# One stage folded into another and three pieces of work moved ahead, in a two-layer decoder with routed experts

## What was changed

Four things are done.

1. The combination moves into the block of `experts_1`. The one-hots of the first 8 sequences are built on VectorE after each piece of the last expert and kept in the even experts' weight memory, which is free by then. The expert outputs are laid out by sequence, so that TensorE transposes them where they are, without GpSimd's copy.
2. In the first expert ScalarE rounds the pieces one step earlier, and GpSimd splits piece 7 ahead of the last sequence's one-hots; VectorE takes that sequence's ranks one step earlier.
3. The routing of layer 0's second to last sequence moves from `experts_0` to the end of `context_attention_0`, with the steps around it reordered; in `experts_0` the plan is made ahead of the shared expert's products.
4. The first two contexts are loaded during `self_attention_1`, and the first is normalised there. At the start of `context_attention_1` ScalarE rounds and GpSimd subtracts the key half of the weights alone, VectorE does the value half, and TensorE waits for them only at the first key product.

```diff
 # 3: end of context_attention_0, TensorE
-            shared.up(pe, 0, 0)
-            pe.wait_ge(pT_ready, 2 * B * UNITS - 1)
-            transposes(UNITS - 1, 1)
-            side("inverse", end, B, None)
+            transposes(UNITS - 1, 1, 0)
+            side("inverse_gate", end, B, 1)
+            values(B * UNITS - 1, 1, UNITS - 1)
...
-            side("gate", end + 3, B, 1)
+            side("gate", end + 3, B + 1, 0)
 # 3: start of experts_0, TensorE and VectorE
-            dispatch.gate(pe, B - 1, 1).then_inc(gate_mm, 1)
-            up(0)
-            pe.wait_ge(dispatch.logits_taken, B)
             dispatch.gate(pe, B, 0).then_inc(gate_mm, 1)
...
-            for q in (B - 1, B):
-                gated(q)
+            dve.wait_ge(gate_mm, 1)
+            dispatch.biased(dve, B)
+            dispatch.place_rows(dve, B - 1, 1)
 # 4: self_attention_1
+        @block.sync
+        def _(sp):
+            for u in range(2):
+                entry.load(sp, u, u)
...
+                if i == B - 3:
+                    entry.statistics(dve, 0, 0)
+                if i == B - 2:
+                    entry.rows(dve, 0, 0)
 # 4: start of context_attention_1: GpSimd, ScalarE, VectorE, TensorE
-            pool.wait_ge(kv_rounded, 1)
-            nc.gpsimd.tensor_tensor(kv_low[:, :, :], w.kv[:, :, :], kv_high[:, :, :].bitcast(F32), ALU.subtract).then_inc(kv_split, 1)
+            pool.wait_ge(kv_rounded, 2)
+            nc.gpsimd.tensor_tensor(kv_low[:, :, 0:512], w.kv[:, :, 0:512], kv_high[:, :, 0:512].bitcast(F32), ALU.subtract).then_inc(kv_split, 1)
-            nc.scalar.copy(kv_high[:, :, :], w.kv[:, :, :]).then_inc(kv_rounded, 1)
+            nc.scalar.copy(kv_high[:, :, 0:512], w.kv[:, :, 0:512]).then_inc(kv_rounded, 2)
+            nc.vector.tensor_copy(kv_high[:, :, 512:1024], w.kv[:, :, 512:1024]).then_inc(values_rounded, 1)
+            dve.wait_ge(values_rounded, 1)
+            nc.vector.tensor_tensor(kv_low[:, :, 512:1024], w.kv[:, :, 512:1024], kv_high[:, :, 512:1024].bitcast(F32),
+                                    ALU.subtract).then_inc(kv_split, 1)
+                        if first(i + 1):
+                            pe.wait_ge(kv_split, 2)
-            pe.wait_ge(kv_split, 1)
 # 2: experts_1, first expert: GpSimd, ScalarE, VectorE
                 split_piece(0, 6)
+                split_piece(0, 7)
                 dispatch.one_hot(pool, LAST, (slots_mm, 2))
-                split_piece(0, 7)
...
+                    if half == 1 and j >= 3:
+                        act.wait_ge(piece_used, s - 2)
+                        round_piece(0, j + AHEAD - 1)
...
-                    if half == 1 and j >= 2:
+                    if s == 2 * NJ - 1:
                         round_piece(0, j + AHEAD)
...
-                    if s == 5:
+                    if s == 4:
                         take_ranks(LAST, 1)
 # 1: experts_1, VectorE, at the end of each step of the last expert
+                        if is_last and u == 1:
+                            one_hot(j)
...
                 take_outputs(E1 - 1)
+                for b in range(B):
+                    rows(b)
+                    if b + SLOTS < B:
+                        one_hot(b + SLOTS)
+                def one_hot(b):
+                    link = chained(dve, comb_chain, b * 2)
...
+                    for n in range(2):
+                        last = nc.vector.tensor_scalar(sel[:, n, :], sh.c("slots")[:T, :], held[:, b, n:n + 1],
+                                                       prob[:, n, b:b + 1], ALU.is_equal, ALU.mult)
+                    link(last)
+                    for n in range(2):
+                        last = nc.vector.tensor_tensor(part[:, n, :, :], bc(sh.hot[:, b, n, :], CAP), mid(sel[:, n, :], E1), ALU.mult)
+                    link(last)
+                    nc.vector.tensor_tensor(oneh[b % SLOTS], part[:, 0, :, :], part[:, 1, :, :], ALU.add).then_inc(ohc_ready, 1)
 # 1: GpSimd's copy goes, and TensorE transposes the outputs in place
-                    for c in range(2):
-                        last = nc.gpsimd.tensor_copy(own_ex[:, u, c, :, :], ex[:, c, :, bass.ds(b * CAP, CAP)])
-                    last.then_inc(ownx_ready, 1)
...
+                        nc.tensor.transpose(ps[:n, k, q * T:(q + 1) * T], oneh[b % SLOTS][:, lo:hi, :].rearrange("p e s -> p (e s)"),
+                                            sh.c("ident")[:T, :T])
+                    if b == 0:
+                        pe.wait_ge(out_taken, E1 + 1)
...
+                                                       ex[:, c, b, lo:hi, :].rearrange("p e s -> p (e s)"), sh.c("ident"))
 # 1: the layout of the expert inputs and outputs
-        sh.ex = sb("ex", [128, 2, E1, B * CAP])
+        sh.ex = sb("ex", [128, 2, B, E1, CAP])
```

More of the change, by code:

```diff
@@ L1133, in unit @@
                     choose("best", "hot")
+                closing = isinstance(b, int) and b == B - 1 and g == UNITS - 1
+                if closing:
+                    dispatch.place_rows(dve, B - 4, 0)
+                    dispatch.choose(dve, B - 3, 1, ("sigmoid", "best", "hot"))
                 side(1)
@@ L1188, in side @@
                                                    inv_wide[:, c * 8:(c + 1) * 8, :].rearrange("p h d -> p (h d)"), ident[:T, :T])
+                    if name == "inverse_gate":
+                        last = dispatch.gate(pe, b - 2, 1 - par)
                 elif name == "result":
@@ L1615, in self_attention_1 @@
+def self_attention_1(nc, sh, w, spare, more, entry):
     H, DH, HALF = 16, 64, 4 * T
@@ L1705, in iteration @@
                 gather(i + AHEAD + 2, par)
+                if i == B - 2:
+                    entry.power(pool, 0)
             sequences(iteration)
@@ L2233, in iteration @@
                     dispatch.keep_low(pool, i - 1, 1 - par)
-                of_context(i + 3)
+                if within(i + 3) and not first(i + 3):
+                    entry.power(pool, i + 3)
                 if within(i - 2):
@@ L2392, in rows_ready, with context_rows @@
                 nc.vector.tensor_scalar(dispatch.xn[:, :], sh.X[:, i - 1, :], ln.mv[:T, 0:1], ln.rstd[:T, :], ALU.subtract, ALU.mult).then_inc(xn_ready, 1)
-            def context_statistics(q, par):
-                if not within(q):
+            def context_rows(i, par):
+                if not within(i + 2) or first(i + 2):
                     return
[L2397 to L2408, removed]
-            def context_rows(i, par):
-                if not within(i + 2):
-                    return
-                dve.wait_ge(ctx_rstd, i + 3)
                 if within(i + 1):
                     dve.wait_ge(side_done[ON_ACT], side.done("context1", i - 1))
-                for j in range(NK):
-                    last = nc.vector.tensor_scalar(cn[:, j, :], ctx_in[:, par, j, :], mv[:, j, 0:1],
-                                                   rstd[:, j:j + 1], ALU.subtract, ALU.mult)
-                last.then_inc(cn_ready, 1)
+                entry.rows(dve, i + 2, par)
             def iteration(i, par):
@@ L2444, in iteration @@
                 evacuate("rows_ranks", i, par)
-                context_statistics(i + 3, 1 - par)
+                if within(i + 3) and not first(i + 3):
+                    entry.statistics(dve, i + 3, 1 - par)
                 inverse_sums(i)
@@ L2634, in experts_1 @@
         spare = lambda at, n: flat_xnT[:, at:at + n]
-        def sequences(eng, step):
-            step(0, 0, False)
-            step(1, 1, False)
-            with eng.Fori(2, B - 1, 2) as b:
-                for u in range(2):
-                    step(b + u, u, True)
-        def one_hot(dve, link, b):
-            for n in range(2):
-                last = nc.vector.tensor_scalar(sel[:, n, :], sh.c("slots")[:T, :], held[:, b, n:n + 1],
-                                               prob[:, n, b:b + 1] if isinstance(b, int) else prob[:, n, bass.ds(b, 1)], ALU.is_equal, ALU.mult)
-            link(last)
-            for n in range(2):
-                last = nc.vector.tensor_tensor(part[:, n, :, :], bc(sh.hot[:, b, n, :], CAP), mid(sel[:, n, :], E1), ALU.mult)
-            link(last)
         ffn = ctx.enter_context(ExitStack())
@@ L2678, in experts_1 @@
         AHEAD = NJ - 2
+        CH = [(0, 3), (3, 6), (6, 8)]
+        Y_BANK = 3
+        SLOTS = 8
+        flat = lambda t: t[:, :, :].rearrange("p c n -> p (c n)")
+        free_gate, free_fc, free_proj = flat(w.even.gate), flat(w.even.fc), flat(w.even.proj)
+        gT = free_gate[:3 * CAP, 0:6 * T].rearrange("p (u q t) -> p u q t", u=2, q=3)
+        oS = free_fc[:3 * CAP, 0:6 * D].rearrange("p (u q n) -> p u q n", u=2, q=3)
+        fit = free_proj.shape[1] // (E1 * CAP)
+        oneh = [(free_proj[:T, b * E1 * CAP:(b + 1) * E1 * CAP] if b < fit else
+                 free_gate[:T, 6 * T + (b - fit) * E1 * CAP:6 * T + (b - fit + 1) * E1 * CAP]).rearrange("p (e s) -> p e s", e=E1)
+                for b in range(SLOTS)]
```

(5 more changed lines are left out.)

306 lines of the change are left out of this document (151 added, 155 removed).

## What the kernel has to compute

```python
# layer 0 experts: E = 16, TOP_K = 2, and one expert shared by all rows (I = 128)
# layer 1 cross-attention: 8 heads of 64, context normalised, then
#   kv = layer_norm(context) @ Wkv                  (256 -> 2 * 512)
# layer 1 experts: E = 8, K = 2, C = 256, H = 1024, capacity: 33 slots per sequence and expert
expert_probs = jax.nn.softmax(top_k_logits, axis=-1)
expert_inputs = buf.at[ei.ravel(), pos.ravel()].add(xr)          # [E, capacity, C]
# every expert: (silu(gate) * fc) @ proj, with 8 pieces of 128 hidden columns each in the kernel
# then out[t] = sum over k of expert_probs[t, k] * expert_out[ei[t, k], pos[t, k]]
```

## Baseline

| | |
|---|---|
| time, median of 3 runs | 1842.51 us |
| time of the profiled execution | 1847.91 us |
| its span | 1845.9 us |
| TensorE matmul (PE) busy | 1648.0 us (89%) |
| TensorE weight load (PEld) busy | 1361.0 us (74%) |
| VectorE (DVE) busy | 1114.3 us (60%) |
| ScalarE (ACT) busy | 888.3 us (48%) |
| GpSimd (POOL) busy | 576.5 us (31%) |
| mean granted clock of TensorE | 0.948 of full |

### Profiler output for the unedited kernel

One profiled execution on the slowest core, in us unless ns is written; L12 is line 12 of the kernel. 1 busy time (PEld: TensorE's weight loads), 2 busy tenths in 40 slices (PEclk: granted clock), 3 DMA queues, 4 the chain that ended last, 5 costly groups with the idle time before them and its releaser, 6 DMA issues. The chain is left out here.

```text
span 1845.9 us, 36898 instructions
## 1 busy us (share of the span) xinstructions
PE 1648.0 (89%) x12703; PEld 1361.0 (74%) x12703; DVE 1114.3 (60%) x2665; ACT 888.3 (48%) x2544; POOL 576.5 (31%) x896
## 2 busy tenths in 40 slices
PE   5997599999998786799999759999999879999988
PEld 3665467777776475688888647777777679999986
DVE  4776467777776443477776535666666434444446
ACT  2333256555555142255555534444444346666644
POOL 2112222433443243322221021323222256444413
PEclk8998699999998898799999879999999989999999
DMA  8000323443350353100000030000000032123001
GB/s 250 0 0 1 117 76 118 128 126 126 126 168 11 131 176 107 28 11 14 14 11 1 1 110 17 18 16 12 18 18 1 1 136 70 69 82 124 1 1 40
DMA packets 87274, 114.25 MB, mean 62 GB/s; under 512 B 4788, under 2 KB 76680, under 8 KB 86888
## 3 DMA queue, kind: packets, MB, share of 16 engines
q1 hardware_dynamic: 82008, 99.56, 16.9%
q0 software_dynamic: 5136, 12.98, 2.1%
HBM read 64.68 MB, written 47.84 MB: 61 GB/s over the span
## 5 line engine op out<-in xcount | busy, mean ns | idle before, releaser
L1027 ACT ACTIVATE c_probs<-ps,c_negmax 112x375 f32<-112x375 f32 x256 | 143.7, 581 | 2.1 <-DVE c_negmax L1126 2.1
L1224 PEld LDWEIGHTS ps<-const,c_probs 112*125 112x125 f32 x768 | 97.8, 193 | 48.1 <-DVE c_pT L1142 27.5
L1126 DVE TENSOR_REDUCE c_negmax<-ps 112x2 f32<-112x750 f32 x128 | 114.2, 934 | 25.6 <-PE ps L1255 25.6
L1224 PE MATMUL ps<-const,c_probs 112*125 112x112 f32 x768 | 115.9, 288 | 3.6 <-ACT c_probs L1027 2.4
L1924 PE MATMUL ps<-xnT,s_qkv 128*128 128x224 f32 x512 | 112.3, 369 | 4.6 <-ACT e_gate_up L1717 4.1
L1733 ACT ACTIVATE s_probs<-ps,s_negmax 112x112 f32<-112x112 f32 x256 | 86.7, 365 | 37.1 <-DVE s_negmax L1791 37.1
L1924 PEld LDWEIGHTS ps<-xnT,s_qkv 128*128 128x128 f32 x512 | 96.1, 196 | 10.7 <-ACT e_gate_up L1717 5.7
L1312 PE MATMUL ps<-parts 128*125 128x256 f32 (+1 forms) x480 | 91.0, 327 | 5.5 <-DVE X L1077 2.4
L2846 DVE TENSOR_TENSOR e_hid_low<-xnT,e_hid_high 128x528 fp32r<-128x528 f32 x56 | 41.5, 742 | 84.6 <-ACT e_hid_high L2763 84.6
L1015 ACT COPY c_pT<-ps 125x672 f32<-125x672 f32 x64 | 46.1, 720 | 84.7 <-PE ps L1224 84.7
L2536 PE MATMUL ps<-const,c_probs 112*125 112x112 f32 x384 | 66.1, 282 | 18.3 <-DVE c_pT L2360 13.0
(11 more groups left out here) (468 smaller groups left out, 5109.9 us busy)
## 6 DMA issues: line engine op xcount, KB each, us to landing
expert_rows<-d_zero SPq DMA_DIRECT2D x16, 2240.0 KB, 11.5
c_ctx_in<-in_ctx SPq DMA_DIRECT2D x32, 375.0 KB
e_x_in<-expert_rows SPq DMA_DIRECT2D x43, 128.0 KB, 2.1
expert_rows<-e_y POOLq DMA_DIRECT2D x43, 128.0 KB, 2.1
e_w_gate_even<-in_L_ffn_w_gate SPq DMA_DIRECT2D x4, 1024.0 KB, 5.0
e_w_fc_even<-in_L_ffn_w_c_fc SPq DMA_DIRECT2D x4, 1024.0 KB, 7.4
e_w_proj_even<-in_L_ffn_w_c_proj SPq DMA_DIRECT2D x4, 1024.0 KB, 10.4
c_kv<-in_L_ffn_w_gate SPq DMA_DIRECT2D x4, 1024.0 KB, 5.1
```

What stands on the lines that cost most here:

```text
L1027: last = nc.scalar.activation(probs[:, g % 2, r, :], ps[:T, r, 0:S], ACT.Exp, bias=negmax[:, par, h:h + 1], accum_out=sums[:, par, h:h + 1])
L1126: nc.vector.tensor_reduce(negmax[:, par, h:h + 3:2], ps[:T, 2 * piece:2 * piece + 2, 0:S], AX.X, ALU.max, negate=True).then_inc(max_done, 1)
L1224: last = nc.tensor.transpose(ps[:KC, BANK_PT + r % 2, k * T:(k + 1) * T], probs[:, g % 2, r, k * KC:(k + 1) * KC], ident[:T, :T])
```

## Expected

TensorE was taken as the limit inside the stages, each gain bounded by a short gap where it idles. The terms 6 + 4 + 2.5 + 4 = 16.5 us gave 1826 us, range 1813 to 1836 us.

## Measured

Run time went down by 0.99%.

| | before | after |
|---|---|---|
| median of 4 runs | 1841.53 us | 1824.74 us |
| lowest and highest | 1839.59 to 1845.58 | 1820.96 to 1826.97 |
| time of the profiled execution, its span | 1847.91, 1845.9 | 1826.97, 1825.3 |
| PE, PEld busy | 1648.0, 1361.0 us | 1645.2, 1360.2 us |
| DVE, ACT, POOL busy | 1114.3, 888.3, 576.5 us | 1118.3, 885.8, 558.4 us |

The kernel became faster: the ratio of after to before is 0.9901, with a 95% interval from 0.9880 to 0.9922, or 16.8 us between the medians. TensorE's work stayed as it was (12703 matmuls in both, 2.8 us less busy time); what went is idle time. GpSimd lost 18 us of copies; that is work beside TensorE, and in the combination the trace of the kernel before puts every wait of TensorE down to VectorE's one-hots and none to the copies.

What follows compares the result with a forecast made beforehand.

Steps and rivals of the forecast that it cites:

- The first expert's pieces: First expert: the 3.7 us wait for GpSimd's split goes, with some given back; a gain of 2.5 us.
- with some of it given back where the one-hots come later: First expert: later one-hots return part of the 3.7 us wait saved, leaving 2.5 us.
- The entry of the cross-attention: Layer 1's cross-attention: of TensorE's 9.00 us idle for split weights, about 2.5 us stays; 6 us counted as gain.
- The routing of layer 0: Layer 0's experts' block, where TensorE waits 4.39 us at the boundary: moving one sequence's round out gains 4 us.
- one sequence's round leaves the experts' block: Layer 0's routing: the round leaves, part comes back at the attention block's end; 4 us counted.
- The combination: Last expert and combination: gains at the head and in the steady part, less the last expert's loss, leave about 4 us.
- the 3 us at the head: Combination's head: of TensorE's 4.36 us wait for the first one-hot, 3 us go.
- The 4 us for the steady part: Combination's steady part: about 45 us, with TensorE busy 9.05 of 10 us, may shrink by 4 us.
- The other side: Strongest way to a slower kernel, ending at 1850 us: one-hots cost 1.5 us in each of 8 steps, attention blocks lengthen.
- Its second half: Attention blocks: the moved routing and context work lengthens them by as much as it saves.

## Looking back

### Why the total came out as forecast and three of its four terms did not

The forecast was 1826 us, and the median was 1824.74 us; the direction and the size are right. The sum of four gains was 16.5 us, and 16.8 us were measured. But only one term was close; of the others two were too large and one far too small, and they made up for each other. That the total agrees is luck.

**The main cause** is two of the four parts, the reordering around layer 1's first expert and the combination inside the experts' block. With the reordering alone undone the kernel reached only 0.9957 of the time before, instead of 0.9901, which is 10.3 us given up, give or take some 6; with the combination alone undone it reached 0.9943, 7.7 us given up, give or take some 5. With either of the other two parts undone it stayed at 0.9908 and 0.9909, which is the changed kernel's time within what the runs resolve. In the traces of before and after the two large parts are worth 8.8 us and 5.5 us. Over the traces of eight kernels the cross-attention with the first expert took 459.6 to 462.5 us in the five with the whole reordering and 469.7 and 471.2 us in the two without it, and the last expert with the combination 79.7 to 80.3 us in the six with the combination inside and 84.8 and 85.3 us in the two without.

**The first expert's pieces** were forecast at 2.5 us and brought about 9. The step that failed is "with some of it given back where the one-hots come later": the forecast priced only the one wait of 3.7 us for GpSimd's split, and behind the later one-hots no wait grew (those for the expert inputs' low part were 5.1 us before and 4.9 us after). The rest has two named sources and one that stays open. Rounding each piece a step earlier on ScalarE cut a wait of 1.97 us for the hidden values' low part to 0.20 us, and rounding the first two pieces ahead of the last slots' move cut a wait for the exponentials from 2.9 to 1.0 us. Both long waits stand in all three kernels without ScalarE's share and in none of the five with it. With only ScalarE's share undone the kernel was 7.9 us slower by the timed runs, give or take some 6, and the cross-attention and the first expert took 466.9 us, against 461.0 us with the whole part and 471.2 us without it. Something was given back, at a place that the forecast did not name: with piece 7 split right behind piece 6 GpSimd runs six splits in a row instead of three, and a VectorE subtraction that began at the row's start ended only in its last split, after 3.51 us instead of 0.44 us; TensorE waited 1.70 us for it. In three of the five kernels with the whole part the subtraction fell there and TensorE waited 1.7 to 1.9 us; in the other two it began later in the row, took 1.71 and 1.96 us, and TensorE did not wait. The open source is TensorE's clock, which was granted at 0.97 of full in the changed kernel's first expert and at 0.91 with the part undone; since another kernel with the changed order had 0.90 there, that share is not surely the part's. Each short wait there had been on a chain of VectorE, ScalarE and TensorE that the forecast did not follow.

**The entry of the cross-attention** was forecast at 6 us. The mechanism was right and its gain was there: the query products follow the transposes of the last normalised rows after 3.2 us instead of 9.6 us, because the wait of 9.00 us for the split weights shrank to the 2.56 us of the block's start. The step that failed is counting this gain without a price. The two context loads that were moved run beside the first gathers of layer 1's self-attention: TensorE's first wait there grew from 15.07 to 18.26 us. With the part undone that wait was 14.88 us, and with the loads alone put off until four sequences had been gathered it was 14.81 us, so the loads made it. Waits of VectorE for the first gathers, in the changed kernel:

```profile
DVE X L1909 <- DMA e_gate_up<-expert_rows,s_row: 15.7, 1, 15.7
```

and with the part undone:

```profile
DVE X L1856 <- DMA s_gathered<-expert_rows,s_row: 12.3, 1, 12.3
```

What remains of the part, some 3 us by these waits, is too little for the timed runs to show: 0.9908 without it and 0.9901 with it. The Trainium skill, "DMA: Bandwidth & Descriptors", section "Rules for kernel authors", says that DMAs issued by different engines run on the same 16 DMA engines and interleave. This case agrees: the loads went out from SyncE's queue and the gathers from GpSimd's, and VectorE had the first gathered rows 7.4 us after the issue of the first gather instead of 3.9 us with the loads put off.

**The routing of layer 0** was forecast at 4 us and brought nothing that could be shown; its 4 timed runs alone could not exclude the 4 us, the traces speak against them. The step that failed is "one sequence's round leaves the experts' block", taken as a gain. The round left it, but a block starts when the last engine of the block before has ended, which was VectorE with its last sum, 2.0 us behind TensorE's last products before and 2.2 us after, and TensorE's wait there stayed: 4.39 us before, 4.95 us after. From the first gate product to the first product of the experts' block was 53.4 us before (567.18 to 620.57) and 54.2 us after (564.88 to 619.08). The block then reached its first gathered rows after 17.0 us (619.08 to 636.11) instead of 19.2 us (620.57 to 639.72), so 1.3 us were left, and with the part undone the same distance, first gate product to first gathered rows, was 71.1 us (565.85 to 636.93) against 71.2 us with it. Over the six kernels with the part that distance was 69.2 to 71.5 us, and 71.1 and 72.5 us in the two without it.

**The combination** was forecast at 4 us and brought 5.5 by the traces. The forecast's loss was of the right size and in the wrong place: it had TensorE stall by some 0.5 us in every step of the last expert, 3.5 us in all. The steps hardly grew, from 4.37 to 4.45 us. A one-hot's five operations follow each other in 1.7 us (0.50, 0.78 and 0.43), not in about 2; the 1.11 us that the forecast took for the products had been read beside GpSimd's copies. They fill the 1.33 us in which VectorE had waited for TensorE and 0.29 us more, and 0.21 us of that come back in the wait for ScalarE. So VectorE became the limit as forecast, but TensorE lost 0.08 us a step by it and not 0.5. From VectorE's second hidden product to its eighth it took 26.7 us with the one-hots and without them. The loss was 4.0 us (33.1 to 37.1 us from the seventh expert's outputs to the last one's), and 3.0 of it fell on the first one-hot, which ran beside GpSimd's last splits and behind the taking of outputs; 0.9 us came at the end, where the last one-hot stands ahead of the last outputs. Behind it 9.5 us were won (52.2 to 42.7 us), where the forecast had 3 and 4 us. Of these the 3 us at the head were right: TensorE's wait of 4.36 us there became 1.09 us. The 4 us for the steady part were too little, some 6 us: TensorE does not wait in it, and a sequence takes it 2.24 us instead of 2.61 us.

**The other side**, the end at 1850 us by one-hots at 1.5 us a step and by attention blocks that grow as much as they save, did not come about: the one-hots cost 4.0 us in all. Its second half was true of one part: by the waits the loads took back half of what the entry had won.

### What to carry to other kernels

Price a moved transfer twice, where it leaves and where it lands: a load that is brought ahead of one stage is beside something in the stage before, and the first gathers of a stage are a bad place for it. Where a stage has several short waits in a row, each ended by another engine, take all of them into the sum when an order is changed, since a step earlier on one engine shortens every link behind it. And undo the parts of a joint change one at a time: a total that comes out right says nothing about its terms.

### What the runs showed of the hardware that was not expected

VectorE's product of two SBUF operands took 0.78 us for a pair of instructions when GpSimd was idle and 1.77 us when GpSimd was subtracting from SBUF, and the sum behind it 0.86 instead of 0.43 us. The Trainium skill, "SBUF — State Buffer", section "Who interferes with whom", says that a VectorE operation with two SBUF inputs and a GpSimd operation that reads SBUF lock each other out of a shared pair of ports; the trace agrees, with GpSimd's operations also slower (0.93 instead of 0.74 us). The price can be far more than double: in the changed kernel's first expert one VectorE subtraction of two SBUF operands took 3.51 us beside a row of six GpSimd splits and ended in the last of them, where the same kind of subtraction two microseconds earlier had taken 0.44 us. The same holds in every kernel here that has this row: the subtraction ended in the row's last split, whether it took 3.5 or 1.7 us.

The same code takes different times from one kernel to the next where TensorE is often idle, and the granted clock moves with it. The end of layer 0's attention with its experts is identical in the kernel before and in the one with the routing undone. Busy time of the engines and granted clock (the third number from the end) in that stretch, before:

```profile
567.18:724.21 157.03, 132.19 (x772) 101.24 (x772) 77.08 (x250) 54.99 (x159) 53.20 (x100) 0.88 0.36 119
```

and with the routing undone:

```profile
565.85:716.47 150.62, 129.14 (x772) 98.59 (x772) 76.73 (x250) 55.10 (x159) 53.22 (x100) 0.91 0.36 124
```

That is 6.4 us for the same 772 matmuls, at clocks of 0.88 and 0.91; 3.1 us of it is TensorE's busy time, with more of it at the clock's lower level of 1.2 GHz, and the rest was not traced. The first expert's stretch shows the same between kernels that have the same code in it: 49.3 us at a clock of 0.97 in the changed kernel, and with the routing undone 52.5 us at 0.90.

```profile
1483.06:1532.37 49.31, 45.31 (x353) 44.34 (x354) 26.88 (x60) 32.95 (x88) 32.88 (x43) 0.97 0.36 127
```

```profile
1474.54:1527.07 52.53, 48.35 (x353) 47.52 (x354) 27.13 (x61) 33.30 (x88) 33.09 (x43) 0.90 0.33 120
```

The six experts behind it, where TensorE is busy for 211 of 213 us and its clock stays at the upper level of 2.4 GHz, took 213.1 to 213.2 us in all eight kernels. The Trainium skill, "TensorE: Matmul & The Clock Gate", section "Part 1: The HAM clock gate", says that the clock has two levels and that the same kernel can run a different number of matmuls at the lower one from run to run; the records of these runs agree. Of 100 stretches of one microsecond in the changed kernel (564 to 664 us) 30 had a granted clock of 0.50, 63 one of 1.00, and 7 lay between, where it changed; and of 19 runs of the kernel before on one chip the shortest, 1833.2 us, had a mean clock of 0.956 and the longest, 1848.4 us, one of 0.947. So a gain of less than some 6 us read between two traces, across stages that idle, is not yet a gain.
